# Expert work in whole and half tiles, one weight block a tile, routing sets of five and three batches in the second layer

**Profile.** One profiled execution on the slowest core, in us unless ns is written; L12 is line 12 of the kernel. 1 busy time (PEld: TensorE's weight loads), 2 busy tenths in 40 slices (PEclk: granted clock), 3 DMA queues, 4 the chain that ended last, 5 costly groups with the idle time before them and its releaser, 6 DMA issues.

```text
span 1353.4 us, 22153 instructions
## 1 busy us (share of the span) xinstructions
PE 1087.5 (80%) x6609; PEld 917.4 (68%) x6609; DVE 823.4 (61%) x2523; ACT 702.1 (52%) x1257; POOL 685.7 (51%) x867
## 2 busy tenths in 40 slices
PE   6667789798837988578999993886999998999940
PEld 5567678687724666456877883765788787888830
DVE  7889988778631111377743475787455553555567
ACT  5446553755423444557876655466635452343534
POOL 0366517575544777630554575005554767744650
PEclk9878789799977999789999997999999998999975
DMA  9812143233526666542243237211465466754848
GB/s 321 220 48 76 48 149 114 76 104 100 159 74 208 178 170 163 181 144 88 72 109 101 65 106 227 86 66 46 140 193 152 143 196 207 239 165 145 291 164 258
DMA packets 123918, 196.05 MB, mean 145 GB/s; under 512 B 19848, under 2 KB 86168, under 8 KB 123032
## 3 DMA queue, kind: packets, MB, share of 16 engines
q1 hardware_dynamic: 103832, 153.35, 38.4%
q0 software_dynamic: 19968, 41.29, 8.8%
HBM read 133.09 MB, written 79.02 MB: 157 GB/s over the span
## 4 chain that ended last, share of the span: by engine, by line
PE 26%; POOL 10%; DVE 9%; issue 6%; DMA 4%; ACT 2%; SPq 0%; POOLq 0%; DVEq 0%; ACTq 0%
PE bank L1233 10%; POOL ys L1206 6%; PE bank L1223 4%; POOL xs L983 4%; PE bank L1224 4%; PE bank L1225 4%; DMA ys<-yo,yidx 2%; PE bank L1419 2%; DVE zr L2194 1%; DMA ain<-shd 1%; PE bank L1411 1%; DVE hid L2266 1%; PE bank L1471 1%; DMA xg<-xs 1%; ACT zr L1650 1%
## 5 line engine op out<-in xcount | busy, mean ns | idle before, releaser
L1206 POOL DMA_INDIRECT ys<-yo,yidx x368 | 358.6, 974 | 308.5 <-DVE yo L2157 124.7
L983 POOL DMA_INDIRECT xs<-zp,sli x256 | 255.2, 997 | 248.1 <-DVE sli L1790 172.8
L1233 PEld LDWEIGHTS bank<-erest,hid 128*128 128x128 f32 x1472 | 180.9, 197 | 34.2 <-issue 31.5
L1233 PE MATMUL bank<-erest,hid 128*128 128x129 f32 (+1 forms) x1472 | 186.0, 281 | 20.9 <-ACT hid L1629 12.0
L1233 PE MATMUL bank<-lf,hid 128*128 128x128 f32 x1024 | 129.5, 288 | 24.8 <-DVE hid L2266 21.5
L1233 PEld LDWEIGHTS bank<-lf,hid 128*128 128x128 f32 x1024 | 126.8, 204 | 31.6 <-issue 19.1
L1419 PE MATMUL bank<-xt,eup 128*128 128x512 f32 x184 | 94.7, 650 | 30.1 <-DMA eup<-wpack_in 15.4
L1637 ACT ACTIVATE hid<-bank,erest 128x512 f32<-128x512 f32 x92 | 61.9, 687 | 88.1 <-PE bank L1225 77.5
L2157 DVE TENSOR_TENSOR yo<-bank,erest 128x258 f32<-128x258 f32 x92 | 36.0, 422 | 107.8 <-PE bank L1233 45.9
L1629 ACT ACTIVATE hid<-bank,erest 128x512 f32<-128x512 f32 x92 | 61.3, 686 | 72.2 <-PE bank L1419 50.6
L1223 PE MATMUL bank<-thi,wr 128*128 128x512 f32 x160 | 78.8, 493 | 14.2 <-DVE hid L2266 7.6
(11 more groups left out here) (355 smaller groups left out, 2400.3 us busy)
## 6 DMA issues: line engine op xcount, KB each, us to landing
xg<-xs SPq DMA_DIRECT2D x92, 260.0 KB
eup<-wup SPq DMA_DIRECT2D x46, 512.0 KB, 4.7
erest<-wrest SPq DMA_DIRECT2D x46, 194.5 KB
erest<-wrest SPq DMA_DIRECT2D x46, 194.0 KB
xs<-sel_in SPq DMA_DIRECT2D x32, 260.0 KB, 4.0
yy<-ys SPq DMA_DIRECT2D x8, 1032.0 KB
yy<-ys SPq DMA_DIRECT2D x8, 1024.0 KB, 8.2
xs<-sel_in SPq DMA_DIRECT2D x4, 1820.0 KB, 19.4
```

The lines of the kernel that those rows point to most:

```text
L983: g.indirect_dma_start(xs[NSETS * layer + SET_OF[b]], bass.IndirectOffsetOnAxis(ap=sli[:, c, t:t + 1], axis=0), zp[:, n % ZR, k, :], None) ...
L1206: g.indirect_dma_start(ys[q], bass.IndirectOffsetOnAxis(ap=yidx[:, u % 4, j:j + 1], axis=0), yo[:, u % 2, j, 0:w], None).then_inc(ysd[u % ...
L1233: ins = mm(bank[:, o * n:(o + 1) * n], hid[:, h, j * P:(j + 1) * P], w(k), start=(k == 0), stop=(k == len(slots) - 1))
```

**Starting point.**

| what | us |
|---|---|
| time, median of 3 runs | 1356.5 (1352.46 to 1357.06) |
| the profiled execution's own time | 1355.43 |
| its span in the trace | 1353.4 |
| TensorE matmuls busy | 1087.5 (80%) |
| VectorE busy | 823.4 (61%) |
| ScalarE busy | 702.1 (52%) |
| GpSimd busy | 685.7 (51%) |

**Task.**

```python
# first layer, feed-forward (K = 2, E = 8)
        logits = xn @ moe_gate_w + moe_gate_b
        topw, topi = jax.lax.top_k(logits, K)
        topw = jax.nn.softmax(topw, axis=-1)
        ...
        h = _gelu(jnp.einsum('bsd,edh->ebsh', xn, ew1) + eb1[:, None, None, :])
        eo = jnp.einsum('ebsh,ehd->ebsd', h, ew2) + eb2[:, None, None, :]
        moe_out = jnp.einsum('ebsd,bse->bsd', eo, w_dense)
# second layer, feed-forward
        p1 = jnp.einsum('btd,ndh->nbth', x, w1) + b1[:, None, None, :]
        p2 = jnp.einsum('btd,ndh->nbth', x, w2) + b2[:, None, None, :]
        glu = jax.nn.silu(p1) * p2
        return jnp.einsum('nbth,nhd->nbtd', glu, w3) + b3[:, None, None, :]
        ...
        scores = jax.nn.softmax(x @ gate_w + gate_b, axis=-1)
        weights, indices = jax.lax.top_k(scores, K)
        ...
        shared = _swiglu_stacked(x, sw1, sb1, sw2, sb2, sw3, sb3).mean(axis=0)
        return shared + routed
# the whole
    s = _L0_attn_ref(xn, ...)
    g = _silu(_L0_ffn_ref(xn, ...))
    x = x + s * g
    xn = _layernorm(x, axis=-1)
    s = _L1_attn_ref(xn, ...)
    g = _silu(_L1_ffn_ref(xn, ...))
    x = x + s * g
```

**Modification.** Tiles have 512 rows (whole) or 256 rows (half). A set of n batches has `NFULL` whole tiles, and then half ones: 12 and 15 for four batches, 16 and 15 for five, 8 and 15 for three. That makes 108 tiles with the rows of 78 whole ones. A half tile runs the same code with half the columns, and sends two indirect DMAs. The table that tells each tile its expert and first row (`tables`) has more steps. Regions and blanks are padded to 256 rows. An expert's weights of both stages lie side by side in DRAM (`wall`; for the first layer a copy made at the start) and come in one transfer a tile into one of three buffers, which is free when the second stage is out; before, the first-stage weights had three buffers, free after the first stage, and the rest had four. In the second layer the sets are batches 0 to 4 and 5 to 7. The durations in `WORK` are new, `PULL` has an entry for every part, and so all orders are new.

```diff
+CH = C // 2
...
-SETS = [[0, 1, 2, 3], [4, 5, 6, 7]]
-NSETS = len(SETS)
-NQ = 2 * NSETS
-SET_OF = {b: h for h, bs in enumerate(SETS) for b in bs}
-REGION = [len(bs) * S + C for bs in SETS]
-ROWS_X = [E * r + (E - 1) * C for r in REGION]
...
-NTILE = [2 * len(bs) * S // C + E - 1 for bs in SETS]
+SETS = [[0, 1, 2, 3], [4, 5, 6, 7], [0, 1, 2, 3, 4], [5, 6, 7]]
+NSETS = 2
+NQ = len(SETS)
+SET_OF = [{b: q for q in qs for b in SETS[q]} for qs in (range(NSETS), range(NSETS, NQ))]
...
+PAIRS = [2 * len(bs) * S for bs in SETS]
+NFULL = [(n // CH - E) // 2 for n in PAIRS]
+NTILE = [n // CH + E - 1 - f for n, f in zip(PAIRS, NFULL)]
...
-TILES = [(q, t) for q in range(NQ) for t in range(NTILE[q % NSETS])]
+ROWS_Y = [n + (2 * E - 1) * 2 * CH for n in PAIRS]
+TILES = [(q, t) for q in range(NQ) for t in range(NTILE[q])]
...
 ZR = 3
 XR = 3
 ER = 3
-RR = 4
...
+def rows_of(q, t):
+    return C if t < NFULL[q] else CH
...
+def sent_before(u, k):
+
+    return sum(16 * rows_of(*TILES[v]) // P for v in range(k, u, 2))
...
+    if s == "E0d" and rows_of(*i) == CH:
+        return (1,)
...
+HALF = {"X0": "PE .31 ACT .45 DVE .25", "E0u": "PE 1 ACT .9", "E0d": "PE 1.05 DVE .45 POOL 2.4",
+        "X1": "PE .31 ACT .36 DVE .7", "E1u": "PE 1.6 ACT .9 DVE .9", "E1d": "PE 1.05 DVE .4 POOL 2.4"}
...
-PULL = {}
+PULL = {"start": 26.57, "rows": 4120.92, "late": 245.6, "rest": -1202.64, "norm": -866.48, "route": 1948.18,
+        "prep": 3277.3, "split": -356.49, "att": 11, "mlp": 121.03, "lambda": -1707.88, "gamma": -3742.77,
+        "again": -2058.28, "dot": -403.86, "spill": -470.96, "tails": 643.25, "tables": -685.36, "weights": -2069.71,
+        "lx": -3228.11, "lw": -1204.92, "x": -14.51, "up": 2111.68, "down": 359.08, "load1": -606.21, "yl": 364.95,
+        "comb": -1822.2, "turn": -1158.17, "rank": 35.27, "lru": -7.64, "mlp1": 11.91, "shared": 3083.39,
+        "yf": 648.99, "fin": -1519.92, "out": 3150.16}
+LINKS = []
...
     elif on == ("LX", "SP"):
-        route = [("RP", (GROUP_OF[k],)) if b < NSETS else ("RQ", (k,)) for k in SETS[b % NSETS]]
+        route = [("RP", (GROUP_OF[k],)) if b < NSETS else ("RQ", (k,)) for k in SETS[b]]
         out = [(("TB", (b,)), "SP"), (("XF", (b,)), "SP")] + [(r, "POOL") for r in route]
         out += [(tile_stage("X", u - XR), k) for k in ("PE", "DVE")] if u >= XR else []
-    elif on == ("LU", "SP"):
-        first1 = BASE[NSETS] <= u < BASE[NSETS] + ER
-        out = [(("TB", (b,)), "SP")] + ([(tile_stage("Eu", BASE[NSETS] - 1 if first1 else u - ER), "PE")] if u >= ER else [])
+    elif on == ("LW", "SP"):
+        out = [(("TB", (b,)), "SP")] + ([(tile_stage("Ed", u - ER), "DVE")] if u >= ER else [])
         out += [(("W3", (1,)), "SP"), (("WR", (0,)), "SP")] if u == 0 else []
-        out += [(("WS", (NW_CHUNKS - 1,)), "SP")] if first1 else []
-    elif on == ("LR", "SP"):
-        out = [(("TB", (b,)), "SP")] + ([(tile_stage("Ed", u - RR), "DVE")] if u >= RR else [])
+        out += [(("WS", (NW_CHUNKS - 1,)), "SP")] if u == BASE[NSETS] else []
     elif s in ("X0", "X1"):
         out = {"PE": [(("LX", i), "SP")], "ACT": [(tile_stage("Eu", u - 2), "PE")] if u >= 2 else [],
...
             def load_rows(q, t):
                 u = BASE[q] + t
                 if u >= XR:
...
                     sp.wait_ge(idx_ready, u - XR + 1)
-                row = sp.value_load(tabi[0:1, q, 1, t:t + 1], min_val=0, max_val=ROWS_X[q % NSETS] - C)
-                sp.dma_start(xg[:, u % XR, :, :].rearrange("p j w -> p (j w)"),
-                             xs[q][bass.ds(row, C), :].rearrange("(p j) w -> p (j w)", j=4)).then_inc(xg_in[u % XR], 16)
-
-            def load_ups(q, t):
-                u = BASE[q] + t
+                n = rows_of(q, t)
+                row = sp.value_load(tabi[0:1, q, 1, t:t + 1], min_val=0, max_val=ROWS_X[q] - n)
+                sp.dma_start(xg[:, u % XR, 0:n // P, :].rearrange("p j w -> p (j w)"),
+                             xs[q][bass.ds(row, n), :].rearrange("(p j) w -> p (j w)", j=n // P)).then_inc(xg_in[u % XR], 16)
+
+            def load_weights(q, t):
+
+                u, layer = BASE[q] + t, q // NSETS
                 if u == 0:
                     sp.wait_ge(w2_out, 64)
-                    sp.wait_ge(w3_out, 64)
+                    sp.wait_ge(w3_out, 80)
                 if u == BASE[NSETS]:
                     sp.wait_ge(raw_out, 32 * (NW_CHUNKS - 1))
                 if u >= ER:
-                    done_on_pe(sp, *tile_stage("Eu", BASE[NSETS] - 1 if BASE[NSETS] <= u < BASE[NSETS] + ER else u - ER))
-                e = sp.value_load(tabi[0:1, q, 0, t:t + 1], min_val=0, max_val=E - 1)
-                if q < NSETS:
-                    src = wpack[:, PACK["e0"]:PACK["e0"] + HC * E, :].rearrange("p (e k) n -> p e (k n)", k=HC)[:, bass.ds(e, 1), :]
-                    sp.dma_start(eup0[:, u % ER, :], src.rearrange("p a w -> p (a w)")).then_inc(eup_in[u % ER], 16)
-                else:
-                    sp.dma_start(eup[:, u % ER, :].bitcast(F32), wup1[bass.ds(e, 1)].rearrange("a p w -> p (a w)"))\
-                        .then_inc(eup_in[u % ER], 16)
-
-            def load_downs(q, t):
-                u = BASE[q] + t
-                wrest, nr = ((wrest0, W0REST), (wrest1, W1REST))[q // NSETS]
-                if u >= RR:
-                    s, i = tile_stage("Ed", u - RR)
+                    s, i = tile_stage("Ed", u - ER)
                     read_out(sp, s, i, len(banks_of(s, i)) - 1)
                 e = sp.value_load(tabi[0:1, q, 0, t:t + 1], min_val=0, max_val=E - 1)
-                sp.dma_start(erest[:, u % RR, 0:nr],
-                             wrest[bass.ds(e, 1)].rearrange("a p w -> p (a w)")).then_inc(erest_in[u % RR], 16)
+                n = (W0UP + W0REST, W1UP + W1REST)[layer]
+                sp.dma_start(ew[:, u % ER, 0:n], wall[layer][bass.ds(e, 1)].rearrange("a p w -> p (a w)")).then_inc(ew_in[u % ER], 16)
 
             for s, i in ORDERS["SP"]:
                 if s == "XI":
...
+                    sp.dma_start(wall[0].rearrange("e p w -> p e w")[:, :, W0UP + 3 * YW:W0UP + 3 * YW + 2],
                                  vec[:, VECS["eb1"]:VECS["eb1"] + 16].rearrange("p (e k) -> p e k", k=2)).then_inc(w3_out, 16)
-                    by_expert = wrest1.rearrange("e p w -> p e w")
+                    sp.dma_start(wall[0].rearrange("e p w -> p e w")[:, :, 0:W0UP],
+                                 wpack[:, PACK["e0"]:PACK["e0"] + HC * E, :].rearrange("p (e k) n -> p e (k n)", k=HC)).then_inc(w3_out, 16)
+                    by_expert = wall[1].rearrange("e p w -> p e w")[:, :, W1UP:]
...
                     u, w = BASE[q] + t, (YW, P)[q // NSETS]
                     read_out(pool, s, i, len(banks_of(s, i)) - 1)
-                    for j in range(4):
+                    for j in range(rows_of(q, t) // P):
                         g.indirect_dma_start(ys[q], bass.IndirectOffsetOnAxis(ap=yidx[:, u % 4, j:j + 1], axis=0),
                                              yo[:, u % 2, j, 0:w], None).then_inc(ysd[u % 2], 16)
...
             def tables(q):
-                h = q % NSETS
-                n = NTILE[h]
-                cbl, own, row, g = cb[:, q, :], tbe[:, q, 0:n], tbr[:, 0:n], ge[:, 0:n, :]
-                iota = cst("iota")[:, 0:n]
...
-                do(v.scalar_tensor_tensor(out=row, in0=own, scalar=float(REGION[h]), in1=row, op0=ALU.mult, op1=ALU.add))
+                do(v.tensor_tensor(nh[:], cbl, cst(f"eR{q}"), ALU.subtract))
+                do(v.tensor_scalar(nh[:], nh[:], 1.0 / CH, (CH - 1.0) / CH - 0.5 + 0.5 / CH, ALU.mult, ALU.add))
+                do(v.tensor_scalar(nh[:], nh[:], MAGIC, -MAGIC, ALU.add, ALU.add))
+                do(v.tensor_scalar(np_[:], nh[:], 0.5, -0.25, ALU.mult, ALU.add))
+                do(v.tensor_scalar(np_[:], np_[:], MAGIC, -MAGIC, ALU.add, ALU.add))
```

More of the change, by code:

```diff
@@ L82, in banks_of @@
         return (1,) if i[0] == 0 else ()
+    if s == "E0d" and rows_of(*i) == CH:
+        return (1,)
     return BANKS.get(s, ())
-WORK = {"FA": "PE .8 DVE .5", "FK": "PE 2.5 DVE 1", "FC": "PE .8 DVE .4", "FR": "PE 1.2 DVE 1.2", "EB": "PE .5 DVE .2",
+WORK = {"FA": "PE 1.2 DVE .4", "FK": "PE 2.7 DVE 1.1", "FC": "PE .8 DVE .6", "FR": "PE 1.9 DVE .9", "EB": "PE .5 DVE .2",
         "XF": "SP 10", "XI": "SP 2.8", "GE": "SP 3.5", "WR": "SP 8",
[14 rows of a table removed]
[14 rows of a table added]
+HALF = {"X0": "PE .31 ACT .45 DVE .25", "E0u": "PE 1 ACT .9", "E0d": "PE 1.05 DVE .45 POOL 2.4",
+        "X1": "PE .31 ACT .36 DVE .7", "E1u": "PE 1.6 ACT .9 DVE .9", "E1d": "PE 1.05 DVE .4 POOL 2.4"}
+HALF = {s: tuple(zip(w.split()[::2], map(float, w.split()[1::2]))) for s, w in HALF.items()}
 WORK = {s: tuple(zip(w.split()[::2], map(float, w.split()[1::2]))) for s, w in WORK.items()}
 def work(s, i):
-    return (("ACT", 0.6), ("PE", 0.4), ("DVE", 1.2)) if (s, i) == ("W", (0,)) else WORK[s]
+    if (s, i) == ("W", (0,)):
+        return ("ACT", 0.6), ("PE", 0.4), ("DVE", 1.2)
+    if s == "LW":
```

(166 more changed lines are left out.)

159 lines of the change are left out of this document (80 added, 79 removed), and 28 rows, old and new, of the table WORK.

**Effect.** New time over old: 0.921, so faster.

The changed kernel takes 1248.17 us (median of 4 runs, 1245.50 to 1250.98); the kernel before took 1355.76 us beside it. The ratio is 0.921, with a 95% interval of 0.9179 to 0.9241: 107.6 us faster. The profiled execution has a span of 1248.2 us.

The account below looks back on a forecast made before the run. The prediction took TensorE to set the pace where expert tiles run late, with no single engine full in the first layer's tiles. It summed 1356 - 49 - 20 - 9 + 22 - 20 = 1280 us, range 1220 to 1345 in 8 cases of 10.

Parts of the forecast that it names:

- the columns: Expert tiles: 14 of 92 whole tiles' columns go, about 78 us of TensorE; counted 49 us second layer, 20 us first.
- the cost of the sets of five and three: Second layer's batch sets: about 9 us gained at the end against 10 us of waiting for five batches.
- idle TensorE time earlier on: Before the late expert tiles: the new orders may fill idle TensorE time, counted as a gain of 20 us.
- half tiles' weight loads: Expert tiles on TensorE: 60 half tiles load full weights for half the columns, allowed 8 us of cost.
- The longer tables: Tables with more steps for the tiles: a cost of 4 us.
- 5.0 us for the first stage of a second-layer tile: TensorE price of a second-layer tile's first stage: about three passes of 1.7 us, 5.0 us together.
- 2.0 us for sixteen matmuls: TensorE price of one tile's second stage, from the groups: 186.0/92 = 2.0 us.
- the 20 us of the first layer: First layer's share of the removed columns: about 20 of 29 us counted, as no single engine is full there.
- 9 us of gain at the end: Reading back at the end: the last set has three batches instead of four, so one batch less, about 9 us.
- 10 us of waiting: Second layer: a set waits for five batches instead of four, a cost of 10 us.
- The rival: Expert tiles: 60 half tiles each wait 2 us for weights, 120 us back, about 1400 us; chance of slower 0.10.

**Why the prediction was right, and where its sum was not.**

The forecast was 1280 us, 1220 to 1345, and faster; measured were 1248.2 us, 107.6 us faster where 76 were forecast. The time lies in the range, and that owes something to luck: the orders were counted 46 us too small and the joint block of weights at nothing, while the columns were counted too large and the cost of the sets of five and three at 1 us net instead of 18 to 26 us. The errors took each other back in part. The largest part of the gain had been counted at less than a third of its size.

**Main cause: the orders.** The forecast counted 20 us for "idle TensorE time earlier on". With the tiles, the weight transfers and the sets of before, and only the scheduler's new durations, constants and searched entries, the kernel took 1288.65 instead of 1354.54 us: 65.9 us, with the same 6609 matmuls. Its TensorE was idle 220.8 us (1284.7 - 1063.9) instead of 265.9 us, and busy 23.6 us less at a mean granted clock of 0.932 instead of 0.912; why its busy time fell is not shown. The page of the kernel with the new orders:

```profile
span 1284.7 us, 22231 instructions
...
PE 1063.9 (83%) x6609; PEld 907.7 (71%) x6609; DVE 819.8 (64%) x2523; ACT 671.6 (52%) x1238; POOL 688.1 (54%) x867
```

Of these orders one piece is isolated: the chain that prepares the first layer's rotated second-stage weights ended at 400 us in the kernel before, 200 us after the first tile's rows were there. Moved ahead by one entry in the otherwise old kernel, after which the scheduler placed the rest anew, it made the first rows leave at 242.9 us instead of 417.5 us and took the time to 1317.05 us, 37.1 us less. The gap could have been read beforehand in the kernel before, from the first tile's transposes, the start of the first transfer of weights and the first stage (start, duration):

```profile
201.00 2.37 PE L1411 MATMUL bank<-con,xg 128*128 128x128 f32 x12 [0.60 <-DVE phik L2039]
406.06 0.37 SPq L870 DMA_DIRECT2D eup<-wpack_in  x1
408.22 4.63 PE L1419 MATMUL bank<-xt,eup 128*128 128x512 f32 x5 [15.45 <-DMA eup<-wpack_in]
```

The first stage's own weights (`wpack_in`) are an input; `load_ups` holds their transfer until the rotated second-stage weights are stored. Waiting only before the second stage's transfer might be another remedy, which no run tried. The forecast looked at how full the engines were, not at when a stage could first begin.

**Columns: 69 us counted, less 8 for half tiles' weight loads; 42 to 49 us measured.** Between two kernels with sets of four that differ in the tiles and in searched orders, half tiles took 1272.09 us to 1222.89 us, or to 1230.32 us with a second search. The longer tables are in these numbers. The mechanism was right: in the first pair TensorE's busy time fell by 51.6 us and the span by 54.7 us. The price was not. The forecast took 5.0 us for the first stage of a second-layer tile by adding the busy times of three lines, but the passes of the three lines interleave and overlap. The timeline of the changed kernel, at a granted clock of 1.00, whole tile first and then half (start, duration):

```profile
944.70 0.39 PE L1256 MATMUL bank<-xhi,ew 128*128 128x512 f32 x1
944.93 0.40 PE L1257 MATMUL bank<-xlo,ew 128*128 128x512 f32 x1
945.17 0.39 PE L1258 MATMUL bank<-xhi,ew 128*128 128x512 f32 x1
945.40 0.28 PE L1256 MATMUL bank<-xhi,ew 128*128 128x256 f32 x1
945.52 0.28 PE L1257 MATMUL bank<-xlo,ew 128*128 128x256 f32 x1
945.64 0.28 PE L1258 MATMUL bank<-xhi,ew 128*128 128x256 f32 x1
```

Passes over 512 columns start 0.23 us apart though each is listed with 0.39 us, so twelve of them take 2.8 us and not 5.0 us. The second stage was overpriced in the same way, with 2.0 us for sixteen matmuls that take 1.8 us in the chain of the kernel before:

```profile
1252.78 1.78 PE bank L1233 x16
```

At these prices seven tiles of the second layer are worth 7 x 4.6 = 32 us and not 49 us, and with the 20 us of the first layer the term would have been 52 us. Passes over 256 columns start 0.12 us apart: half tiles lose nothing to their weight loads in this stretch, so nothing here speaks for the 8 us allowed for that. The Trainium skill's "Perfetto Trace Analysis", section "Identifying the Most-Contended Engine", says that the busy share of matmuls is not a good measure of how close a kernel is to the roofline, because pipelined instructions look smaller in the trace. In this trace the listed times mislead too, but the other way: 0.39 us are listed for passes that start 0.23 us apart. The Trainium skill's "TensorE: Matmul & The Clock Gate", section "Back-to-back issue gap", gives N/2.4 + 2.5 ns for a single matmul by itself at the higher clock, by estimate 216 ns for 512 columns and 109 ns for 256, and less, some 131 ns, for 512 columns in a sustained stream. The trace shows 0.23 and 0.12 us, a little longer than the first and far from the second.

**Sets of five and three: 9 us of gain at the end and 10 us of waiting counted; 18 to 26 us of loss measured.** At searched orders, sets of four in both layers took 1222.89 and 1230.32 us, sets of five and three 1248.68 us, and the changed kernel itself 1248.17 us. The gain at the end was sized well: from the last send of a tile to the end it is 33.3 us (1248.2 - 1214.9) instead of 40.9 us (1215.5 - 1174.6). The rest was not. With five batches the second layer's first tile stage starts at 834.9 us, 157 us after the first layer's last one, and with four at 731.9 us, 7 us after it; the last routed rows are sent at 1059.1 us instead of 1010.1 us. At like searches TensorE's busy time is nearly the same (1013.7 and 1011.1 us), and its idle time 23.7 us longer. The forecast priced the wait as 10 us of one stage; the stage began 103 us later. But the lost time isn't in that pause: with sets of five and three TensorE was 20.3 us behind by 700 us (564.4 us busy instead of 584.7 us), half of it by 400 us, where both kernels still run the first layer with the same sets, and from 700 to 900 us it was busier (187.7 us instead of 180.0 us). So the loss comes with the sets and the orders that a search finds for them; by what way is open.

**The joint weight block: not counted; its sign is open.** With whole tiles and sets of four it was 16.6 us faster than two transfers at searched orders, and 28.6 us slower with an empty `PULL`. In the slower kernel of the second pair the prepared weights were stored at 367 us, in its partner at 242 us, so that difference may come from the order and not from the block.

**The rival, half tiles bound by their weights at about 1400 us, did not come.** TensorE's matmuls waited 8.6 + 6.7 us, 15.3 us in all, for their weights (`ew`) in the whole changed kernel, where the rival had 120 us, though the DMA share rose to 0.80 at 265 GB/s between 1100 and 1200 us:

```profile
PE bank L1256 <- DMA ew<-wall: 8.6, 10, 1.7
...
PE bank L1453 <- DMA ew<-wall: 6.7, 5, 3.7
```

The sum along the runs: orders -65.9 us, joint block -16.6, half tiles -49.2, sets of five and three +25.3 make -106.4 us, where the two kernels differ by 107.6 us. The shares hold along this path; another order of the steps shares them out otherwise. The longer tables were not measured alone.

**What to carry to other kernels.**

In a statically ordered kernel, look for the stage whose inputs are complete long before it starts and name the input that comes last; here one entry that moved that chain ahead was worth 37.1 us. Better durations and constants in the scheduler were worth 53.5 us with the tiles, transfers and matmuls unchanged. Take a matmul's price from the spacing of starts in the timeline, not from summed busy times of lines that interleave. Test parts of a combined change one by one with orders searched for each: one part of this one cost 18 to 26 us, and the change without it runs at 1222.9 or 1230.3 us, by the search.

**What was not expected of the hardware.**

Matmul passes over 256 columns start 0.12 us apart while the weight loads of 128x128 beside them are listed with 0.19 us each: as listed, loads overlap one another as well as the passes, and in this stretch, at a granted clock of 1.00, a half tile took half of a whole tile's time in its first stage. And the same 6609 matmuls are listed with different busy times under different orders, which the mean granted clock doesn't explain by itself: 1087.5 us at 0.912 in the kernel before, 1065.8 us at 0.921 with the scheduler's new durations and constants, but 1085.3 us and 1062.7 us at the same 0.931 in two kernels with whole tiles and the joint block that differ in their orders. What sets it is open.
